# The maxima split ahead of two low halves, and the last pair's output added behind bias, gate and x

### Which function is being tuned?

```python
xn = _layernorm(x)
q, k, v = split(xn @ w_qkv.T)                  # 16 heads of 64
q = q * cos + rotate_half(q) * sin + fenc      # k alike
attn = softmax(q @ k.T * 64 ** -0.5)
s = (attn @ v).reshape(n, 1024) @ w_out.T + b_out
g = silu(routed_experts(xn) + shared_mlps(xn))
out = x + s * g
```

### What does the change do?

In step 1 of a unit, where GpSimd has both low halves of the step to make (units 2 and 3 of a head), it now splits the maxima ahead of them and no longer behind them. In the other units the order stays.

At the end, the last two blocks of 512 tokens get bias, gate and x into s_acc in steps 2 and 3 of the last unit, or behind it, ahead of the last pair's share of the output. That share is multiplied by the scale and the gate when it comes, and added. The last unit's normalisation moves from GpSimd to VectorE, and the last block's gate is copied out of PSUM.

```diff
@@ -1043,7 +1043,9 @@
                 elif kind == "out_proj":
                     t = slice(QT * it[1], QT * it[1] + QT)
                     src = src.rearrange("p (t d) -> p t d", t=QT)
-                    if isinstance(g, int) and g == 0:
+                    if g == PAIRS - 1 and it[1] >= NQ - 2:
+                        last_pair(it[1], k)
+                    elif g == 0:
                         V.tensor_copy(s_acc[:, t, :], src).then_inc(aux_free, 1)
                     else:
                         V.tensor_tensor(s_acc[:, t, :], src, s_acc[:, t, :], ALU.add).then_inc(aux_free, 1)
@@ -1184,7 +1186,34 @@
                         take_rec(U, g)
                     if last and NQ < U < UNITS - 1 and s == STEPS - 1:
                         finish(U - 1 - NQ, k)
+                    if last and U == UNITS - 1 and s == 2:
+                        dve.wait_ge(aux_free, on_dve(k))
+                        bias_out(NQ - 2)
+                        gate_out(NQ - 2)
+                    if last and U == UNITS - 1 and s == 3:
+                        bias_out(NQ - 1)
                 return k
+
+            def bias_out(c):
+
+                t = slice(QT * c, QT * c + QT)
+                link(V.scalar_tensor_tensor(out=s_acc[:, t, :], in0=s_acc[:, t, :], scalar=wmax[:, 2:3],
+                                            in1=bout_sb[:].unsqueeze(1).to_broadcast([P, QT, D]),
+                                            op0=ALU.mult, op1=ALU.add))
+
+            def gate_out(c):
+                dve.wait_ge(ld_again, DMA)
+                t = slice(QT * c, QT * c + QT)
+                link(V.tensor_tensor(s_acc[:, t, :], s_acc[:, t, :], gate[:, t, :], ALU.mult))
+                link(V.tensor_tensor(s_acc[:, t, :], s_acc[:, t, :], x_again[:, t, :], ALU.add))
+
+            def last_pair(c, k):
+
+                t = slice(QT * c, QT * c + QT)
+                dve.wait_ge(aux_ready, k + 1)
+                link(V.scalar_tensor_tensor(out=o_sb[:, t, :], in0=aux_bank(k).rearrange("p (t d) -> p t d", t=QT),
+                                            scalar=wmax[:, 2:3], in1=gate[:, t, :], op0=ALU.mult, op1=ALU.mult))
+                V.tensor_tensor(o_sb[:, t, :], o_sb[:, t, :], s_acc[:, t, :], ALU.add).then_inc(fin, 1)
 
             def finish(c, k):
 
@@ -1194,11 +1223,7 @@
                 link(V.scalar_tensor_tensor(out=s_acc[:, t, :], in0=s_acc[:, t, :], scalar=wmax[:, 2:3],
                                             in1=bout_sb[:].unsqueeze(1).to_broadcast([P, QT, D]),
                                             op0=ALU.mult, op1=ALU.add))
-                if c < NQ - 1:
-                    link(V.tensor_tensor(s_acc[:, t, :], s_acc[:, t, :], gate[:, t, :], ALU.mult))
-                else:
-                    dve.wait_ge(gate_turned, NQ)
-                    link(V.tensor_tensor(s_acc[:, t, :], ps_s[:, 0, 0, :].rearrange("p (t d) -> p t d", t=QT), s_acc[:, t, :], ALU.mult))
+                link(V.tensor_tensor(s_acc[:, t, :], s_acc[:, t, :], gate[:, t, :], ALU.mult))
                 V.tensor_tensor(o_sb[:, t, :], s_acc[:, t, :], x_again[:, t, :], ALU.add).then_inc(fin, 1)
 
             while k < len(PRE):
@@ -1215,11 +1240,14 @@
             for U in range(1, UNITS):
                 k = unit(U, PAIRS - 1, k, True)
             take_rec(UNITS, PAIRS - 1)
-            finish(NQ - 2, k)
-            for it in (("turn_o", NQ - 1), ("out_proj", NQ - 1)):
-                aux(it, k, PAIRS - 1, 0, False, 0)
-                k += 1
-            finish(NQ - 1, k)
+            dve.wait_ge(rec_ready, UNITS * PAIRS)
+            V.tensor_tensor(o_sb[:, QT * (NQ - 1):, DH:], o_raw[:, (UNITS - 1) % 2, :, 0:DH],
+                            o_rec[:, (UNITS - 1) % 2, :].unsqueeze(2).to_broadcast([P, QT, DH]), ALU.mult).then_inc(o_ready, 1)
+            dve.wait_ge(gate_turned, NQ)
+            link(V.tensor_copy(gate[:, QT * (NQ - 1):, :], ps_s[:, 0, 0, :].rearrange("p (t d) -> p t d", t=QT)))
+            gate_out(NQ - 1)
+            k += 1
+            aux(("out_proj", NQ - 1), k, PAIRS - 1, 0, False, 0)
 
 
         @block.gpsimd
@@ -1306,11 +1334,14 @@
                     L = U * STEPS + s
                     sl = STEPS * (U % NQ) + s
                     post = not (isinstance(g, int) and U + UNITS * g == 0)
+                    split = s == MAX_AT and not (last and U + 1 >= UNITS)
+                    if split and not shared(L + LEAD - 1):
+                        split_max(U + 1, g)
                     if not (last and L + LEAD - 1 >= PAIR_STEPS):
                         low_probs(L + LEAD - 1, g)
                     for it in items(U, s, last):
                         k += 1
-                    if s == MAX_AT and not (last and U + 1 >= UNITS):
+                    if split and shared(L + LEAD - 1):
                         split_max(U + 1, g)
                     if prep and sl in ADD_AT:
                         rope_add(ADD_AT.index(sl), hn)
@@ -1348,7 +1379,6 @@
                     k = unit(U, g, k, False)
             for U in range(1, UNITS):
                 k = unit(U, PAIRS - 1, k, True)
-            normalise(UNITS, PAIRS - 1)
 
 
 SWAP = np.concatenate([np.arange(1, DH, 2), np.arange(0, DH, 2)])
```

### What does the profiler show before the change?

One profiled execution on the slowest core, in us unless ns is written; L12 is line 12 of the kernel. 1 busy time (PEld: TensorE's weight loads), 2 busy tenths in 40 slices (PEclk: granted clock), 3 DMA queues, 4 the chain that ended last, 5 costly groups with the idle time before them and its releaser, 6 DMA issues.

```text
span 1375.8 us, 41839 instructions
## 1 busy us (share of the span) xinstructions
PE 1319.1 (96%) x17363; PEld 864.1 (63%) x17363; DVE 1190.7 (87%) x2139; ACT 1201.8 (87%) x1916; POOL 1154.7 (84%) x1191
## 2 busy tenths in 40 slices
PE   6988999999999999999999999999999999999997
PEld 3766655666666666666666666666656666666665
DVE  6786788898989898988999898989898899989883
ACT  5865688998999989998999899998999899989997
POOL 5866779897989889888989798988988898979866
PEclk8999999999999999999999999999999999999999
DMA  5101102020212112020202020211112020203101
GB/s 192 40 11 31 39 17 68 14 70 7 53 27 52 32 35 51 24 59 17 69 17 66 10 63 15 53 31 47 39 30 53 18 68 18 66 10 73 33 2 32
DMA packets 38876, 56.82 MB, mean 41 GB/s; under 512 B 9184, under 2 KB 20864, under 8 KB 38016
## 3 DMA queue, kind: packets, MB, share of 16 engines
q1 hardware_dynamic: 38688, 54.16, 15.7%
HBM read 11.01 MB, written 1.05 MB: 9 GB/s over the span
## 4 chain that ended last, share of the span: by engine, by line
PE 57%; POOL 14%; ACT 13%; DVE 9%; issue 5%; DMA 1%; SPq 0%; POOLq 0%; ACTq 0%; DVEq 0%
PE ps_s L660 10%; PE ps_s L661 10%; PE ps_a L475 10%; POOL pl L1291 8%; PE ps_o L688 5%; PE ps_o L687 5%; PE ps_o L685 5%; ACT ph L865 5%; ACT pf L873 3%; DVE max_p L1022 3%; ACT ps_s L876 3%; POOL turn L1271 2%; POOL swapped L1269 2%; PE ps_a L498 2%; POOL qk_lo L1263 1%
## 5 line engine op out<-in xcount | busy, mean ns | idle before, releaser
L1291 POOL TENSOR_TENSOR pl<-pf,ph 128x512 f16<-128x512 f32 x640 | 731.3, 1160 | 136.8 <-ACT pf L873 132.7
L1022 DVE TENSOR_REDUCE max_p<-ps_a 128x1 f32<-128x512 f32 x1007 | 677.2, 682 | 94.0 <-PE ps_a L475 81.6
L865 ACT ACTIVATE ph<-ps_s 128x1024 f16<-128x1024 f32 x512 | 530.3, 1036 | 88.9 <-PE ps_s L661 84.3
L685 PE MATMUL ps_o<-v,ph 128*128 128x65 f16 x4096 | 447.2, 192 | 1.2 <-POOL pl L1291 1.0
L687 PE MATMUL ps_o<-v,ph 128*128 128x64 f16 x4096 | 447.8, 193 | 0.0
L688 PE MATMUL ps_o<-v,pl 128*128 128x65 f16 x4096 | 446.3, 192 | 0.0
L685 PEld LDWEIGHTS ps_o<-v,ph 128*128 128x128 f16 x4096 | 380.2, 96 | 66.8 <-POOL pl L1291 1.8
L687 PEld LDWEIGHTS ps_o<-v,ph 128*128 128x128 f16 x4096 | 376.1, 96 | 68.8
L660 PE MATMUL ps_s<-qm,km 128*128 128x512 f16 x1024 | 387.4, 378 | 11.0 <-DVE pl L1159 9.8
L661 PE MATMUL ps_s<-qm,km 66*128 66x512 f16 x1024 | 389.3, 380 | 0.0
L475 PE MATMUL ps_a<-km,qm 128*128 128x512 f16 x1007 | 382.1, 379 | 0.0
(11 more groups left out here) (191 smaller groups left out, 1406.9 us busy)
## 6 DMA issues: line engine op xcount, KB each, us to landing
swapped<-turn SPq DMA_DIRECT2D x256, 64.0 KB, 2.1
km<-qk_hi SPq DMA_DIRECT2D x32, 128.0 KB, 2.4
qm<-qk_hi SPq DMA_DIRECT2D x32, 128.0 KB, 2.4
qm<-qk_lo SPq DMA_DIRECT2D x32, 128.0 KB, 2.4
km<-qk_hi SPq DMA_DIRECT2D x64, 64.0 KB, 2.0
qm<-qk_hi SPq DMA_DIRECT2D x16, 256.0 KB, 3.5
km<-qk_lo SPq DMA_DIRECT2D x16, 256.0 KB, 4.1
w_sb<-w SPq DMA_DIRECT2D x2, 1024.0 KB, 6.7
```

What stands on the lines that cost most here:

```text
L685: mm(dst[:, 0:OW], ph[:, L % 4, c], v_sb[a][:, kt, 0:OW], start=(kt == 0 and qt == 0), stop=False, skip_group_check=True)
L865: nc.scalar.activation(ph[:, L % 4, :].rearrange("p (i q) -> p i q", i=2), ps_s[:, L % 2, :, :], ACT.Exp, scale=SCALE)\
L1022: V.tensor_reduce(max_p[:, U % 2, qt, kc:kc + 1], src, AX.X, ALU.max).then_inc(aux_free, 1)
L1291: G.tensor_tensor(pl[:, L % 4, c], pf[:, n % PF, :], ph[:, L % 4, c], ALU.subtract).then_inc(pl_pool, 1)
```

### How long did it take before?

| | |
|---|---|
| time, median of 3 runs | 1377.32 us (1375.56 to 1377.73) |
| the profiled execution's own time | 1377.63 us |
| its span | 1375.8 us |
| TensorE (PE) busy | 1319.1 us, 96% |
| VectorE (DVE) busy | 1190.7 us, 87% |
| ScalarE (ACT) busy | 1201.8 us, 87% |
| GpSimd (POOL) busy | 1154.7 us, 84% |
| granted TensorE clock, mean | 0.991 of full speed |

### Faster or slower?

The kernel now needs 1.2% less time.

The changed kernel takes 1361.85 us (median of 4 runs, 1361.33 to 1362.25) against 1377.53 us for the kernel before (4 runs, 1375.56 to 1378.14). The ratio is 0.9877, with a 95% interval of 0.986 to 0.9893: 15.7 us or 1.2% faster, where 8.6 us had been forecast.

A forecast was written before the change was run, and what follows sets the result against it. TensorE, busy for 96% of the span, was taken to set the time; 6.5 us from the moved split and 2.1 us at the end sum to 8.6 us saved: 1368.7 us, range 1365.5 to 1374.5 us.

The forecast's parts named there:

- TensorE sets the time there: Where the split maxima are transposed, TensorE was taken to set the time, being busy for 96% of the span.
- the seven waits vanish: At the transpose of the split maxima, nearly all seven TensorE waits for GpSimd, 8.8 us together, should vanish.
- The split was to come 2.2 us earlier: In GpSimd's order, the split ahead of two low halves comes some 2.2 us earlier, more than the longest wait, 1.8 us.
- the moved split gains 6.5 us, of 8.8 us of waiting,: At the transpose of the maxima, 6.5 of the 8.8 us TensorE waits for GpSimd were counted as gain.
- the 2.3 us that was to return as waits for the delayed low halves or for ScalarE: Part of the 8.8 us gain was to return as TensorE waits, since GpSimd has as much work as before.
- the 0.7 us of the split: Two GpSimd low halves come about 0.7 us later; TensorE uses them a step later, so most delay is hidden.
- the end saves 2.1 us: Behind the last product, two fewer VectorE passes save about 1.45 us and moving the normalisation 0.7 us, together 2.1 us.
- the early bias and gate passes fall into idle time of VectorE: In the last unit, these passes were to fall into VectorE's idle time; no separate size was given.
- The strongest way to the other side: Delayed low halves hold TensorE at nearly all 32 moved splits, about 0.3 us each, 10 us together: near 1381 us; slower: 0.04.

### Why was the prediction right in its direction and wrong in its size?

**The main cause.** The kernel is faster because TensorE no longer stands at the transpose of the row maxima, which it can do only when GpSimd has split them into two f16 parts. With this split moved ahead of the two low halves and nothing else changed, the kernel took 1361.88 us against 1377.96 us, the whole gain of the change; with the split moved the other way, behind one low half more, it took 1423.4 us against 1379.31 us. The new end alone took 1376.88 us against 1377.96 us. The eight pairs of heads (0 to 7) run in eight units of 512 queries each (0 to 7). In the two profiled executions the moved split is worth 10.76 us in unit 2 of the 8 pairs, 2.34 us in unit 3 and 1.99 us in unit 7, together 15.1 us.

**That TensorE sets the time there** was right. In units 2 and 3 of pair 4 it is now busy for the whole length of the unit (17.34 of 17.34 us, 16.44 of 16.44 us).

**That the seven waits vanish** was right: 8.8 us in the kernel before, none after. The split was to come 2.2 us earlier; in unit 2 of pair 4 it came 4.20 us behind the unit's start instead of 6.43 us. There was an eighth long wait, in unit 2 of pair 6, which the profile puts down to VectorE's maxima, and so to a row that the forecast did not count; it vanished too:

```profile
PE ps_a L479 <- DVE max_p L1022: 0.7, 1, 0.7
```

**That the moved split gains 6.5 us, of 8.8 us of waiting,** is the step that failed, by two mis-sized terms: it gained 15.1 us. The first is the size of the waiting itself: 8.8 us was read from one row of the matmuls alone. The transpose of the maxima takes them as its weights, and it is the load of these weights that cannot begin before the split. Where the wait is short, the matmuls ahead of it are on record as running through most of it (unit 3 of pair 4 shows TensorE busy for 16.59 of 16.72 us), and no matmul's row shows it. The rows of the weight loads, in the waits of the kernel before, do:

```profile
PEld ps_a L479 <- DVE max_p L1022: 7.6, 6, 1.5
...
PEld ps_a L479 <- issue: 6.7, 19, 1.9
```

These are 25 waits and 14.3 us. Eight of them are long, one in unit 2 of each pair: the six of the first row, and one of 1.9 and one of 0.8 us in the second. Fifteen are short, 0.22 or 0.23 us each, in unit 3 of all pairs and in unit 7 of the first seven; the profile names no engine for them that would have drawn the eye. The other two, 0.7 us together, are left after the change. So 13.6 us of these rows are gone, of the 15.1 us gained. The rest, some 0.06 us in each of the 23 waits, is time that these rows cannot show: in the dense stream there a weight load starts every 0.03 us and is recorded as 0.10 us long, so the next one is late before the one ahead of it ends. One of the short waits shows it, in unit 3 of pair 4, the load and the one ahead of it, first of the kernel before and then of the changed kernel:

```profile
844.24 0.10 PEld L688 LDWEIGHTS ps_o<-v,pl 128*128 128x128 f16 x1
844.57 0.10 PEld L479 LDWEIGHTS ps_a<-eye,max_h 128*128 128x128 f16 x1 [0.23 <-issue]
```

```profile
833.55 0.10 PEld L688 LDWEIGHTS ps_o<-v,pl 128*128 128x128 f16 x1
833.58 0.10 PEld L479 LDWEIGHTS ps_a<-eye,max_h 128*128 128x128 f16 x1
```

The row says 0.23 us, the start of the load comes 0.30 us sooner, and the unit is 0.28 us shorter. Taken so, from start to start, the 23 waits shrink by 15.1 us together, which is the whole gain.

With the split moved ahead in units 2 and 6 alone the kernel took 1366.05 us, and all the 0.29 us of each unit 3 and 7 were left lying, so these short waits are real costs and not the shadow of the long ones.

The second mis-sized term is the 2.3 us that was to return as waits for the delayed low halves or for ScalarE. None returned: with the split alone moved, TensorE's waits for GpSimd's low halves are the same 1.0 us in 3 times as before, and in the heads its waits for ScalarE are the same too (1.7 us in 2, 0.2 us in 1). The forecast had itself given the reason, that the low halves are used a step later: the 0.7 us of the split fit into that distance.

**That the end saves 2.1 us** was right where it looked: behind the last unit 2.00 us were saved, by the two passes and the normalisation that the prediction had named. But **that the early bias and gate passes fall into idle time of VectorE** was wrong. VectorE was idle, yet GpSimd was making the last low halves, which the last unit waits for. The passes lengthen that unit from 13.74 to 15.09 us; with the four passes left out it is 13.74 us again. So the end is worth 0.65 us, by the trace; the time of the kernel with the new end alone (ratio 0.9994, 0.9983 to 1.0005) cannot be told from that of the kernel before.

The page "SBUF — State Buffer" of the Trainium skill, section "SBUF: two separate sides", says that an instruction of VectorE with two SBUF inputs and one of GpSimd that reads SBUF share a pair of ports, that the one that starts first holds it for its whole length, and that the other is blocked. The trace agrees in kind: five low halves took 6.95 us beside the passes and 5.76 us without them, and a pass 1.53 us instead of 0.69. It does not agree in size: with both engines busy each started its next instruction 1.56 us later, where a pass and a low half one after the other would take 0.69 + 1.15 = 1.84 us (an estimate from their times without each other).

**The strongest way to the other side**, delayed low halves that hold TensorE up at nearly all splits that move, did not happen. (31 splits move, not the 32 that the forecast counted; and 1377.3 us with 10 us lost and 2 us won at the end is 1385.3 us, so its 1381 us let over 4 us of the 8.8 us come back.) TensorE's waits for GpSimd's low halves rose from 1.0 to 2.2 us with the whole change, all of it in the last unit beside the early passes, and not at all with the split alone.

**Not foreseen, and not the change's:** two stretches of the two profiled executions differ for other reasons. The one ahead of the heads' second unit, up to ScalarE's first copy of sums out of PSUM, is 1.07 us shorter with the same instructions. Unit 6 of the last pair is 1.21 us longer, since the granted clock falls to half there behind a wait of 1.9 us for VectorE, while the kernel before has the same wait and keeps its clock; with the old order of GpSimd put back in this unit alone, it stayed at 18.91 us, and with the old order everywhere and only the new end, it was 19.05 us. I had put this loss down to GpSimd's wait for the maxima, and that is refuted; why the clock fell in the one and not in the other is open. The two stretches nearly cancel. That 15.1 and 0.65 us make 15.75 us, beside 15.7 us between the medians, is closer than the runs allow and partly luck: the first stretch alone ranged over 5 us in eight executions.

### What carries over to other kernels?

When one engine serves a short step of the bottleneck engine and a long one in the same queue, the order in that queue decides: put the short step that is needed soonest ahead of the long ones that have slack. Size such a wait from the rows of the weight loads as well as of the matmuls, above all from many small waits put down to "issue", and check it by the length of a repeated stretch. A wait that has the same cause can stand in several rows, under several names. Work that is moved into one engine's idle time is only free if no engine that the end waits for shares something with it.

### What did the runs show of the hardware?

- Behind a wait of 1.9 to 2.9 us TensorE's granted clock fell from 1.00 to 0.50, that is from 2.4 to 1.2 GHz, for some 3 us in most cases, but not each time: with the split still later it fell in unit 2 of six of eight pairs, behind waits of 2.0 to 2.9 us, and stayed in the two others, with the same instructions and waits of 2.2 us. The six units grew by 2.7 to 3.9 us and the two by 1.1 us. Where the clock fell, the wait cost more than itself. The page "TensorE: Matmul & The Clock Gate" of the Trainium skill, section "What's actually happening", also knows only a half and a full rate, and says that the same kernel starts with a different number of matmuls at the lower one from run to run. The traces agree with the first, 0.50 and 1.00; the second no run here shows, but the same unit ran at full clock in one kernel and partly at half in another.
- Passes of VectorE with two operands in SBUF took 1.53 us instead of 0.69 to 0.75 us while GpSimd was making low halves, and GpSimd's low halves beside them 1.60 us instead of 1.16 us.
- In the dense stream ahead of the transpose weight loads start every 0.03 us and are recorded as 0.10 us long, so the row of a wait leaves out some 0.06 us of it: 13.6 us by the rows, 15.1 us from start to start.
- From the first copy of sums on, units of the same instructions repeat between executions to a few hundredths of a us, while the stretch ahead of it ranged over 5 us in eight executions.
